# Windowed attention with a feed-forward: output sums ahead of v's diagonal, q's remainder on GpSimd behind it, v's first transpose a slot earlier

**Profiler page.** One profiled execution on the slowest core, in us unless ns is written; L12 is line 12 of the kernel. 1 busy time (PEld: TensorE's weight loads), 2 busy tenths in 40 slices (PEclk: granted clock), 3 DMA queues, 4 the chain that ended last, 5 costly groups with the idle time before them and its releaser, 6 DMA issues.

```text
span 355.7 us, 9808 instructions
## 1 busy us (share of the span) xinstructions
PE 276.9 (78%) x3803; PEld 191.0 (54%) x3803; DVE 298.8 (84%) x497; ACT 255.2 (72%) x495; POOL 165.7 (47%) x125
## 2 busy tenths in 40 slices
PE   0753767758977999888948897798879898777985
PEld 0213423655566756665537556665656567565952
DVE  5224999989799979998859979997999899999655
ACT  1851345689969795989568986999599959574752
POOL 4192163566536652577151753666357625422310
PEclk9995557999999899999989999999999998989899
DMA  4546312751473236622751256324650346000103
GB/s 131 135 75 50 115 59 41 153 48 61 50 165 28 90 69 114 89 91 64 115 87 9 90 85 161 24 90 75 146 51 31 72 51 89 29 32 2 61 2 119
DMA packets 148554, 27.14 MB, mean 76 GB/s; under 512 B 135573, under 2 KB 139801, under 8 KB 148509
## 3 DMA queue, kind: packets, MB, share of 16 engines
q1 hardware_dynamic: 148508, 26.51, 37.9%
HBM read 13.91 MB, written 4.19 MB: 51 GB/s over the span
## 4 chain that ended last, share of the span: by engine, by line
DVE 44%; PE 23%; ACT 13%; issue 13%; SPq 3%; DMA 2%; POOL 1%; DVEq 0%; ACTq 0%; POOLq 0%
DVE v_diag L789 12%; DVE row_max L795 6%; DVE row_sum L801 5%; ACT att L650 4%; PE ps_m L1111 4%; DVE pt L811 4%; PE ps_s L1052 4%; PE ps_o L1093 3%; DVE stats L750 3%; PE ps_m L1032 2%; PE ps_t L1077 2%; DVE vt L778 2%; PE ps_s L1062 2%; PE ps_m L1026 2%; ACT pt L639 2%
## 5 line engine op out<-in xcount | busy, mean ns | idle before, releaser
L477 POOL TENSOR_TENSOR probs<-probs,inv_sum 128x1024 f32<-128x1024 f32 x32 | 61.2, 1914 | 71.8 <-DVE inv_sum L807 71.8
L624 ACT ACTIVATE probs<-ps_s 128x512 f32<-128x512 f32 x64 | 38.0, 594 | 56.1 <-PE ps_s L1062 55.8
L1093 PEld LDWEIGHTS ps_o<-pt,v_diag 128*128 128x128 f16 x1488 | 51.6, 100 | 47.2 <-issue 30.9
L789 DVE TENSOR_SCALAR v_diag<-v_parts,batch_of_row 128x2048 f16<-128x2048 f16 x64 | 68.0, 1093 | 7.5 <-PE ps_o L1093 7.4
L1093 PE MATMUL ps_o<-pt,v_diag 128*128 128x64 f16 x1488 | 55.4, 195 | 22.9 <-DVE v_diag L789 11.0
L1052 PE MATMUL ps_s<-k_diag,q_diag 128*128 128x64 f16 x1536 | 61.0, 200 | 9.1 <-DMA q_diag<-q_parts 7.3
L1052 PEld LDWEIGHTS ps_s<-k_diag,q_diag 128*128 128x128 f16 x1536 | 58.9, 103 | 11.9 <-issue 11.0
L471 POOL TENSOR_TENSOR v_parts<-vt,v_parts 128x1024 f16<-128x1024 f32 x16 | 37.1, 2316 | 40.5 <-ACT v_parts L616 40.5
L795 DVE TENSOR_REDUCE row_max<-ps_s 128x16 bf16<-128x512 f32 x64 | 42.0, 656 | 11.9 <-PE ps_s L1052 11.8
L811 DVE TENSOR_TENSOR pt<-ps_t,pt 128x512 f16<-128x512 f32 x62 | 42.1, 680 | 7.9 <-ACT pt L639 7.7
L650 ACT ACTIVATE att<-ps_o 32x256 f32<-32x256 f32 x124 | 46.0, 371 | 1.8 <-PE ps_o L1093 0.7
(11 more groups left out here) (115 smaller groups left out, 410.3 us busy)
## 6 DMA issues: line engine op xcount, KB each, us to landing
x_sb<-in_x SPq DMA_DIRECT2D x8, 512.0 KB, 3.6
c_sb<-in_ctx SPq DMA_DIRECT2D x8, 512.0 KB, 4.4
k_diag<-k_parts SPq DMA_DIRECT2D x32, 128.0 KB, 2.4
q_diag<-q_parts SPq DMA_DIRECT2D x128, 32.0 KB, 2.4
xr_sb<-in_x SPq DMA_DIRECT2D x8, 512.0 KB, 3.5
result<-x SPq DMA_DIRECT2D x14, 256.0 KB, 2.0
x<-in_L_ffn_qweight SPq DMA_DIRECT2D x4, 256.0 KB, 4.4
result<-x_sb SPq DMA_DIRECT2D x2, 256.0 KB, 2.0
```

The lines of the kernel that those rows point to most:

```text
L477: pool.tensor_tensor(src, src, inv_sum[:, o % 2, :].unsqueeze(2).broadcast_to([P, CELLS, KB]), ALU.mult).then_inc(normed, 1)
L624: act.activation(bank_of_probs(k), ps_s[k % S_BANKS][:, :], ACT.Exp, scale=float(HD) ** -0.5).then_inc(exped, 1)
L789: op = dve.tensor_scalar(v_diag[:, :, blocks, :, b, :], src, batch_of_row[:, b:b + 1], None, ALU.mult)
L1093: last = pe.matmul(value_banks(at, q // 2)[:, q % 2, cell:cell + 64], v_diag[:, vp * 2 + half, 4 * q + j, :, :, :] .rearrange("p h b c -> ...
```

**Old kernel.**

| | before |
|---|---|
| median of 3 runs | 357.47 us (355.94 to 358.37) |
| the profiled execution | 357.51 us, span 355.7 us |
| mean granted TensorE clock | 0.931 of full speed |
| busy: TensorE matmul, VectorE, ScalarE, GpSimd | 78%, 84%, 72%, 47% of the span |
| chain that ended last, by engine | VectorE 44%, TensorE 23%, ScalarE 13%, issue 13% |
| its largest line | `v_diag` on VectorE, L789: 12% of the span |
| `v_diag` multiplies, L789 | 64, 68.0 us, mean 1093 ns |
| transposes of v, L778 | 16, 19.7 us, mean 1234 ns |
| GpSimd remainder of q, L461 | 16, 21.7 us, mean 1357 ns |
| GpSimd normalisation, L477 | 32, 61.2 us, mean 1914 ns |

**Reference program.**

```python
def _L0_xattn_ref(x, cond, Wq, bq, Wk, bk, Wv, bv, Wo, bo):      # HEADS = 8, WINDOW = 16
    B, C, T = x.shape                                            # 32, 64, 512
    hd = C // H
    q = _pointwise(Wq, bq, x)
    k = _pointwise(Wk, bk, cond)
    v = _pointwise(Wv, bv, cond)
    k = jnp.pad(k, ((0, 0), (0, 0), (pad_left, pad_right)))
    v = jnp.pad(v, ((0, 0), (0, 0), (pad_left, pad_right)))
    idx = jnp.arange(T)[:, None] + jnp.arange(W)[None, :]
    k_win = k[:, :, idx].reshape(B, H, hd, T, W)
    v_win = v[:, :, idx].reshape(B, H, hd, T, W)
    qh = q.reshape(B, H, hd, T)
    dots = jnp.einsum('bhdt,bhdtw->bhtw', qh, k_win) * hd ** (-0.5)
    attn = jax.nn.softmax(dots, axis=-1)
    out = jnp.einsum('bhtw,bhdtw->bhdt', attn, v_win)
    return _pointwise(Wo, bo, out.reshape(B, C, T))

def _L0_ffn_ref(x, qweight, qzeros, scales, g_idx, bias):
    W = dequantize(qweight, qzeros, scales, g_idx)               # 4-bit weights, 512 x 512
    out = jnp.matmul(x2d, W, preferred_element_type=jnp.float32)
    out = out.astype(jnp.float16).reshape(x.shape[:-1] + (W.shape[1],))
    return (out + bias).astype(x.dtype)

x = x + _L0_xattn_ref(_layernorm(x, axis=-1), ctx_4096, Wq, bq, Wk, bk, Wv, bv, Wo, bo)
x = x + _L0_ffn_ref(_layernorm(x, axis=-1), qweight, qzeros, scales, g_idx, bias)
```

**Change tried.** In slot 3 VectorE runs the output sums of the step before last ahead of the second two multiplies of v's first diagonal, instead of behind them (slot 2 is left as it was). GpSimd's remainder of q for the next step's first pair also waits until this diagonal is written. The transpose of the first half of the next step's v moves from slot 6 to slot 5, where it stands ahead of the diagonal multiply of that slot.

```diff
--- before.py
+++ after.py
@@ -458,6 +458,9 @@
             def rest_of_q(at, pr):
 
                 pool.wait_ge(q_out, at.after(2, pr))
+                if at.k > 0 and pr == 0:
+
+                    pool.wait_ge(v_diag_ready, at.shift(-1).after(2, 0))
                 pool.tensor_tensor(q_parts[:, :, pr, 1, :], q32[:, :].rearrange("p (f t) -> p f t", f=2),
                                    q_parts[:, :, pr, 0, :], ALU.subtract).then_inc(q_rest, 1)
 
@@ -878,6 +881,8 @@
                         group_tables()
                     if cur and not done and 1 <= s <= KC:
                         dequantise(s - 1)
+                    if done2 and s == 3:
+                        outputs(at.shift(-2), 1)
                     if done2 and s == 1:
                         rest_of_x2t(at.shift(-2), 0)
                         rest_of_x2t(at.shift(-2), 1)
@@ -887,9 +892,9 @@
                         v_diagonals(at.shift(-1), 1, range(2, NB))
                     if cur and s in (2, 3):
                         v_diagonals(at, 0, (range(0, 2), range(2, NB))[s - 2])
-                    if done2 and s in (2, 3):
-                        outputs(at.shift(-2), s - 2)
-                    if nxt and s == 6:
+                    if done2 and s == 2:
+                        outputs(at.shift(-2), 0)
+                    if nxt and s == 5:
                         turn_v(at.shift(1), 0)
                     if done and s in (6, 7):
                         residual(at.shift(-1), s - 6)
```

**Outcome.** New time over old: 1.0187, so slower.

The kernel became slower: 363.76 us median (362.94 to 364.36, 4 runs) against 357.46 us of the kernel before (4 runs), ratio 1.0187 with a 95% interval of 1.0149 to 1.0225. The forecast was 351.8 us, between 348.3 and 356.2.

A forecast was written before the change was run, and what follows sets the result against it. VectorE was taken to pace the kernel, busy 84% of the span. Slot 6 wins 1.1 us in each of steps 2 to 6, 5.5 us, plus part in steps 0 and 1: 357.5 less 5.7 gives 351.8 us, between 348.3 and 356.2.

The forecast's parts named there:

- the diagonal multiplies are slow because GpSimd runs beside them: Slot 3, VectorE: about 1.9 of the two multiplies' 3.41 us are lost beside GpSimd; one undisturbed takes 0.73 us.
- the output sums cost 1.0 us ahead of the multiplies: Slot 3, VectorE: sums take about 1.0 us over GpSimd's normalisation, so slot 4's maxima start 1.6 us earlier.
- q's remainder ends 1.1 us later and ScalarE moves by 0.9 us: Slots 3 and 4: GpSimd's remainder ends at 240.0 instead of 238.87; ScalarE's next copy of q moves by 0.9 us.
- ScalarE has room for it: Slot 5: ScalarE's 0.5 us of waiting absorbs the delay; copy of v ends about 245.85, not 245.49, exponentials within 0.1 us.
- the first two steps have a part of the gain: Steps 0 and 1 get part of the 1.1 us that each of steps 2 to 6 wins.
- the transpose out of slot 6 saves 1.1 us there: Slot 6, VectorE: goes from remainder straight to residual without the 1.23 us transpose; less 0.1, about 1.1 us won.
- The way to the other side: All seven steps: ScalarE's 0.9 us delay reaches TensorE and VectorE, early transpose delays slot 6's maxima; about 361 us, slower 0.09.

**Why the prediction was wrong.**

Times in a step are counted here from the start of slot 3's work on VectorE: the multiplies before, the output sums that now stand ahead of them after.

**The main cause.** GpSimd's new wait made q's remainder end 2.08 us later in the step (at 4.94 instead of 2.86 us), because it now stands behind a bias add, an output add and two multiplies of VectorE. ScalarE may overwrite its only fp32 copy of q when that remainder has been computed, so it stood idle 1.87 us in a step in the middle of the kernel, 10.1 us in six steps. The wait passed through its copies of q and k to TensorE's projections of k and v, the value sums and back to VectorE. Three kernels show it. Without GpSimd's wait the changed kernel took 356.7 us instead of 363.8. With the wait kept and a second fp32 copy of q it took 352.8 us, against 357.4 before the change. With the output sums put back behind the multiplies it took 358.2 us.

**What the same wait cost at the start.** Of the 6.2 us by which VectorE's last maxima are late, 2.2 were lost by the end of the second step, and up to there the output sums have no part. In the first step ScalarE waited 4.8 us for q's remainder. The remainders of k and the transfers of k to TensorE's operand tile came later with it, and TensorE waited 2.96 us for these transfers at the start of the second step. In the second step ScalarE waited again, 1.05 us. With the second fp32 copy of q TensorE's wait for the transfers was 0.75 us, ScalarE had none for q's remainder, and the kernel was 0.2 us ahead of the one before at the end of the second step.

**Right: the diagonal multiplies are slow because GpSimd runs beside them.** I expected the two of slot 3 to fall from 3.41 us to about 1.5; they took 1.41 together (1.40 without GpSimd's wait, where they ran behind the remainder), and the one of slot 5 fell from 1.32 to 0.71 us.

**Wrong, the first step that failed: the output sums cost 1.0 us ahead of the multiplies.** I let them run over the rest of GpSimd's normalisation at the price they had behind the multiplies. But the bias add, which reads two SBUF tiles, started while GpSimd's normalisation still ran, and there it took 1.58 instead of 0.42 us: it started at 240.61 and ended at 242.19, 0.28 us after the normalisation (240.00 to 241.91). The fp32 output add went from 0.69 to 1.53 us in the same way in the kernels where it met q's remainder. So the lost time was moved rather than removed: VectorE won 0.84 us at the start of slot 4 where I had 1.6, and without GpSimd's wait it won nothing there. The Trainium skill, "SBUF — State Buffer", section "Who interferes with whom", says that a VectorE instruction with two SBUF inputs contends with a GpSimd instruction that reads SBUF; its section "Summary: rules for kernel authors" adds that the second one to issue blocks until the first finishes. By that rule the bias add ends just behind the normalisation; the trace agrees, with 242.19 against 241.91.

**Wrong in size: q's remainder ends 1.1 us later and ScalarE moves by 0.9 us.** The remainder came 2.08 us later, and ScalarE's copy started at 5.03 instead of 3.08, a delay of 1.95 us; the bias add's extra 1.16 us covers the difference. With the sums behind the multiplies the remainder came 1.0 us later, and ScalarE's copy 0.88 us later, nearly what I had reckoned.

**Wrong for the delay that came: ScalarE has room for it.** I found 0.5 us of waiting in slot 5 and put the copy of v 0.36 us later. For the delay that I had reckoned this holds in the step that I had read: with the sums behind the multiplies the copy of v ended at 9.61 instead of 9.48, and VectorE's remainder of the probabilities in slot 6 started at 12.30 instead of 12.33. For a delay of 1.95 us it does not. The copy of v ended at 10.68 (251.29 less 240.61) instead of 9.48, 1.20 us later, and the remainder of the probabilities in slot 6 came 1.03 us later, where I had 0.1. TensorE now waited for ScalarE's copy of k (10.1 us in all, 0.6 before).

**Wrong: the first two steps have a part of the gain.** They lost 2.18 us. My sum had no term for the later transfers of k, nor for ScalarE's wait in these steps, where VectorE has other work. With GpSimd's wait and the sums behind the multiplies the kernel was 1.65 us late at the end of the second step, and with the wait as the only change 1.79 us; these kernels took 0.3% and 0.6% longer than the one before.

**Wrong: the transpose out of slot 6 saves 1.1 us there.** I read VectorE's 0.84 us wait in slot 6 and stopped at the first instruction behind it. The residual, next in line once the transpose is gone, needs TensorE's output projection and waited for it by 0.79 us. The transpose moved alone shortened the way to the residual by 0.29 us a step, and the kernel took 357.3 us, no different from 357.4.

**The way to the other side was the one that happened.** I had named ScalarE's delay passing through the copies of q, k and v to TensorE and back, and priced it at 361 us; a kernel slower by over 1% had a chance of 0.09. The path was as described, but the price was too low: I took 0.9 us for the delay and left out the transfers. The early transpose, which I had counted among its causes, has no part in it, as the kernel took 364.9 us with the transpose back in slot 6. The chance was too low because I took the sums' 1.0 us, and with it the 0.9 us of delay, as certain: in that step the slack holds at 0.9 us and not at 1.95.

**What to carry to other kernels.**

When two engines slow each other down, work out for each candidate order which instruction will stand beside the other engine's, and price that one as slowed: here a bias add took over 1.16 us of what the multiplies had lost. Before adding a wait to an engine with much idle time, look for who waits for its output and with how many buffers, and do it for the first steps by themselves, as their other work differs: the same wait left this kernel at 352.8 us with two buffers and at 363.8 with one. And when an instruction is taken out of a full slot, ask what the next one waits for: here 1.23 us were taken out and 0.29 won.

**What the runs showed of the hardware.**

An fp16 add with both inputs in SBUF, 128x512, took 0.42 us alone and 1.58 us when it started 1.30 us before the end of a GpSimd multiply. The fp32 add of the same size took 0.69 us alone and 1.53 us in two kernels in which a GpSimd subtraction had started ahead of it: by 0.35 us in the kernel without GpSimd's wait, by 0.22 us in the one with the sums behind the multiplies. In both the add ended 0.54 us behind the subtraction (239.19 against 238.65, 240.78 against 240.24). The subtractions, which had started while VectorE's bias add ran, took 1.34 and 1.21 instead of 1.16 us. The maxima, which read PSUM, and the row sums, which read one SBUF tile, kept their 0.68 and 1.21 us beside GpSimd's subtractions.
